# Gate and up matmuls with both token halves for each weight tile, in two sets of four PSUM banks, once all eight chunks are normed

## The chip, the cores and the metric

The program runs on all 8 cores of one Trainium2 chip, each core with the same instructions and its own share of the tokens. Cores 2b and 2b+1 take batch b; each of the two owns every other block of 128 tokens, eight blocks in all, so 1024 tokens. The time of a run is the time of its slowest core in microseconds (us). Three runs of the kernel before gave 2612.27, 2614.84 and 2614.9 us.

## The reference

One transformer layer with the norm behind each residual sum:

```python
Q = x @ WQ.T + bQ                          # x is (4, 2048, 2048)
K = (x @ WK.T + bK)...                     # 4 groups of 128, tiled to 16 heads
V = (x @ WV.T + bV)...
scores = einsum('btd,bsd->bts', Q, K)      # causal, one score map over all heads
attn = softmax(scores) / sqrt(128)
x = layernorm(x + (attn @ V) @ proj)
gate = silu((x @ fp8(gate_w)) * gate_scale)    # 2048 -> 6144
up = (x @ fp8(up_w)) * up_scale
y = ((gate * up) @ fp8(down_w)) * down_scale   # 6144 -> 2048
x = layernorm(x + y)
```

fp8(w) is w rounded to e4m3. The kernel rounds the float32 weights itself, and carries each activation as a high and a low bf16 (or float16) part, so that every product takes two matmuls.

## The kernel before

**Stages.** TensorE (PE in the profile) works through projections and attention up to 550.7 us, through gate and up to 1876.8 us, and through down to 2585 us; then come the last norms and the output. In attention the core's eight blocks of tokens are called chunks, in the order n = 0 to 7. For each chunk `out_proj(n)` (lines 413 and 414) multiplies by proj; VectorE (DVE) adds the residual (`resid_norm`, line 658), takes the statistics and the reciprocal root; ScalarE (ACT) in `normalize` (lines 815 and 816) writes the normed chunk as bf16 `XH` and as float32 `RES`; VectorE in `x_low` (line 665) makes the low part `XL`; and SyncE (SP) in `turn_x` (lines 259 and 260) issues two transposing transfers into `XT`, each of which adds 16 to the semaphore `s_xt` (shown as normed_turned). So `s_xt` is 128 once four chunks are in place and 256 once all eight are.

**Gate and up.** There are 48 tiles `ic` of 128 inner features, each with a gate weight tile and an up weight tile of 128 x 2048 (`GA`, `UA` for even `ic`, `GB`, `UB` for odd). The tokens are split into two halves `h` of 512. One entry (ic, h) of the list `SEQ` is a gate group and an up group of 32 matmuls each: 16 steps `d`, two matmuls a step (high and low part of the tokens, lines 454 and 455) with the same 128 x 128 weights. The list begins (0,0), (1,0), (0,1), (1,1), and from tile 2 on takes h = 0 and h = 1 of each tile in turn. Half 0 reads chunks 0 to 3, half 1 reads chunks 4 to 7. Entry number sq uses the PSUM banks 2(sq mod 4) and 2(sq mod 4)+1, and so comes back to them four entries later.

**Around it.** For each entry ScalarE makes the silu of the gate bank (line 845), and VectorE in `make_f` (lines 705, 707, 709) multiplies it with the up bank into `FF` (semaphore `s_fu`, f_made) and splits that into `FH` or `FR` (semaphore `s_F`, f_split). Behind the second half of a tile VectorE rounds the two weight tiles of tile ic+2 (`round_job`, four instructions, lines 496 to 502); SyncE loads them ahead (`load_ws`). Tiles from 20 on are stored to memory and read back in down. In the last four entries VectorE also rounds the first eight weight tiles of down, two behind each `make_f` (`round_down`, lines 496 to 502 again, on 128 x 512). VectorE, ScalarE and SyncE each work in the order of their program.

**Down.** It has four column quarters `hq`. In each, PE goes through 40 steps, one weight tile against the eight chunks' banks (lines 480, 481), then finishes bank by bank with the last eight weight tiles (lines 490, 491). In the first step the bank of chunk c waits for `s_fu` at 93 + c//2, that is for the FF of the last four entries in turn. SyncE issues the weight tiles `RAW` of down, at most four ahead of VectorE; the ninth stands in its queue behind the store of the last f tile and six loads of stored f tiles, the first two of which wait for that store.

Of the kernel before, what the change touches and what calls it, by code (L numbers as in the profile page):

```python
# [34 lines left out]
DC, IC = D // 128, I // 128  # L35
# [24 lines left out]
NCHUNK = 8  # L60
LQ = [7 - n for n in range(NCHUNK)]
NGR = [(lq + 2) // 2 for lq in LQ]
G0 = [sum(NGR[:n]) for n in range(NCHUNK + 1)]

SEQ = [(0, 0), (1, 0), (0, 1), (1, 1)] + [(ic, h) for ic in range(2, IC) for h in range(2)]
SEQ_NO = {s: i for i, s in enumerate(SEQ)}
NSEQ = len(SEQ)
JOBS = [(m, ic) for ic in range(2, IC) for m in range(2)]
# [9 lines left out]
def build_program():  # L78
# [38 lines left out]
    XT = at("XT", [128, 8, 4096], BF16, KV_OFF)  # L117
# [37 lines left out]
             for i in range(NHOME)]  # L155
# [9 lines left out]
    BANK = [es.enter_context(nc.psum_tensor(f"BANK{i}", [128, 512], F32)) for i in range(8)]  # L165
# [24 lines left out]
    s_S, s_mk, s_negm, s_exp, s_p1, s_p2, s_rz = (sem("score_done"), sem("score_masked"), sem("negmax"), sem("exp_done"),  # L190
                                                  sem("p_hi"), sem("p_lo"), sem("rowscale"))
    s_pt = [[sem(f"p_turned{i}_{g}") for g in range(4)] for i in range(2)]
    s_Z, s_z1, s_z2 = sem("pv_done"), sem("z_hi"), sem("z_lo")
    s_ztr = [sem(f"z_turned{i}") for i in range(2)]
    s_P, s_res, s_ln, s_xn, s_xl, s_xt = (sem("out_proj_done"), sem("resid_added"), sem("ln_stats"), sem("normed"),
                                          sem("normed_lo"), sem("normed_turned"))
# [3 lines left out]
    s_q, s_G, s_U, s_sg, s_fu, s_F = (sem("weight_rounded"), sem("gate_done"), sem("up_done"), sem("silu_done"),  # L200
                                      sem("f_made"), sem("f_split"))
# [150 lines left out]
    def tensor_program(e):  # L352
# [77 lines left out]
                out_proj(n - 1)  # L430
        out_proj(NCHUNK - 1)

        for sq, (ic, h) in enumerate(SEQ):
            for m, done in ((0, s_G), (1, s_U)):
                bank = BANK[2 * (sq % 4) + m]
                if sq >= 4:
                    e.wait_ge(s_fu, sq - 3)
                elif m == 0:
                    e.wait_ge(s_xt, 32 * (4 if h == 0 else 8))
                    if sq == 2:  # L440
                        e.wait_ge(s_z1, NCHUNK)
                    elif sq == 3:
                        e.wait_ge(s_res, 4 * NCHUNK)
                    else:
                        e.wait_ge(s_exp, G0[NCHUNK])
                if ic < 2:
                    e.wait_ge(s_q0, 2 * ic + m + 1)
                else:
                    e.wait_ge(s_q, 2 * (ic - 2) + m + 1)
                w = GU[ic % 2][m]  # L450
                k0 = 4 if h == 0 else 0
                for d in range(DC):
                    lw = w[:, d * 128:d * 128 + 128]
                    e.matmul(bank[:], lw, XT[:, k0:k0 + 4, d * 128:d * 128 + 128], start=d == 0, stop=False)  # L454
                    mm = e.matmul(bank[:], lw, XT[:, k0:k0 + 4, 2048 + d * 128:2048 + d * 128 + 128], start=False, stop=d == DC - 1)  # L455
                mm.then_inc(done, 1)

        def f_tile(hq, i):
            if i < NHOME:
# [3 lines left out]
        for hq in range(4):  # L463
            for ix in range(NIOUT):
# [8 lines left out]
                for c in range(8):  # L473
# [7 lines left out]
                    mm = e.matmul(BANK[c][:], f[:, 1, cs], WD[t % NOUT][:], start=False, stop=False)  # L481
                mm.then_inc(s_Dt, 1)
            for c in range(8):
                cs = slice(c * 128, c * 128 + 128)
                for ix in range(NIOUT, IC):
# [5 lines left out]
                    mm = e.matmul(BANK[c][:], f[:, 1, cs], WD[t % NOUT][:], start=False, stop=ix == IC - 1)  # L491
# [29 lines left out]
    def vector_program(e):  # L521
# [171 lines left out]
        def make_f(sq):  # L693
            ic, h = SEQ[sq]
            f = FHOME[ic] if ic < NHOME else FR[ic % 2]
            hs = slice(512 * h, 512 * h + 512)
            if ic >= NHOME + 2 and h == 0:
                e.wait_ge(s_fs[ic % 2], 16 * ((ic - NHOME) // 2))
            if ic == 4 and h == 0:
                for n in range(2):  # L700
                    e.wait_ge(s_xst[n], 16 * 4)
            e.wait_ge(s_U, sq + 1)
            e.wait_ge(s_sg, sq + 1)
            ff = FF[sq % 2]
            e.scalar_tensor_tensor(ff[:], BANK[2 * (sq % 4) + 1][:], USC[:, ic:ic + 1], SG[sq % 2][:], MUL, MUL).then_inc(s_fu, 1)  # L705
            e.wait_ge(s_fu, sq + 1)
            e.tensor_copy(f[:, 0, hs], ff[:])
            e.drain()
            e.tensor_tensor(f[:, 1, hs], ff[:], f[:, 0, hs], SUB).then_inc(s_F, 1)
# [8 lines left out]
        job = 0  # L718
        for sq, (ic, h) in enumerate(SEQ):
            make_f(sq)  # L720
# [30 lines left out]
    def scalar_program(e):  # L751
# [60 lines left out]
        def normalize(n):  # L812
            e.wait_ge(s_ln, n + 1)
            need(e, s_xt, 32 * n)
            e.activation(XH[:], RES[n % 2][:], AF.Identity, bias=NMR[n % 2], scale=RSTD[n % 2])
            e.activation(RES[n % 2][:], RES[n % 2][:], AF.Identity, bias=NMR[n % 2], scale=RSTD[n % 2]).then_inc(s_xn, 1)
# [24 lines left out]
        normalize(NCHUNK - 1)  # L841
        for sq, (ic, h) in enumerate(SEQ):
            e.wait_ge(s_G, sq + 1)
# [41 lines left out]
    with nc.Block() as blk:  # L885
        @blk.tensor
        def _(eng):
            tensor_program(eng)

        @blk.vector  # L890
        def _(eng):
            vector_program(eng)

        @blk.scalar
        def _(eng):
            scalar_program(eng)

        @blk.gpsimd
        def _(eng):
            gpsimd_program(eng)  # L900

        @blk.sync
        def _(eng):
            sync_program(eng)
# [55 lines left out]
```

## Time and profile before

| | |
|---|---|
| median of three runs | 2614.84 us |
| the profiled execution | 2612.16 us |
| span of its slowest core (core 7) | 2610.6 us |
| spans of the other cores | 2589.0 to 2605.6 us |
| PE, VectorE, ScalarE busy | 93%, 61%, 9% of the span |
| granted TensorE clock, mean of a core | 0.967 to 0.971 of full speed |

The span runs from the first to the last instruction of the slowest core; 1.6 us of the execution lie outside it. A busy PE is not PE at its peak, since a matmul's recorded 379 ns overlap the next one's: where matmuls follow each other, the distance between two starts is what counts. Clock 1.00 is 2.4 GHz and clock 0.50 is 1.2 GHz.

### The profile page before, as it was taken

How to read it: one execution, taken by the hardware profiler on the slowest of the kernel's cores; microseconds unless marked ns; L12 is line 12 of the kernel's file. 1: busy time of each engine (PE TensorE's matmuls, PEld its weight loads, DVE VectorE, ACT ScalarE, POOL GpSimd, SP SyncE). 2: the span in 40 equal slices, each digit the busy share in tenths (PEclk: the TensorE clock that was granted, in tenths of full speed). 3: DMA queues.
4: the chain of work that ended last, by engine and by line, in shares of the span. 5: the costliest groups of instructions: out<-in, count | busy, mean ns of one | idle time of the engine just before them, and what ended most of it. 6: DMA issues, size and time to landing. Idle time of an engine off the chain costs nothing.

```text
span 2610.6 us, 30684 instructions; the slowest of 8 cores (2589.0 to 2610.6 us)
## 1 busy us (share of the span) xinstructions
PE 2425.9 (93%) x11056; PEld 1088.3 (42%) x11056; DVE 1602.7 (61%) x2253; ACT 228.0 (9%) x326; POOL 24.9 (1%) x50
## 2 busy tenths in 40 slices
PE   7998687589999999999999999999999899999996
PEld 3443233234444444444444444444444343443442
DVE  7765646647566565565665665655565846657567
ACT  2221222220000000000000000000000000000002
POOL 0000000000000000000000000000000000000000
PEclk9999798889999999999999999999999999999998
DMA  8776566662222122122232232222297255275373
GB/s 232 208 202 204 161 157 145 167 168 91 71 70 92 65 81 81 65 97 97 89 104 90 92 110 83 103 97 73 88 321 228 69 170 193 57 219 161 93 230 142
DMA packets 162885, 343.78 MB, mean 132 GB/s; under 512 B 73120, under 2 KB 73168, under 8 KB 145968
## 3 DMA queue, kind: packets, MB, share of 16 engines
q1 hardware_dynamic: 157744, 314.10, 39.8%
q0 software_dynamic: 4992, 27.72, 3.1%
q8 instruction: 90, 1.47, 0.2%
q14 instruction: 59, 0.48, 0.1%
HBM read 290.91 MB, written 35.65 MB: 125 GB/s over the span
## 4 chain that ended last, share of the span: by engine, by line
PE 77%; DMA 7%; DVE 7%; SPq 3%; issue 2%; DVEq 2%; ACT 1%; POOL 0%; ACTq 0%; POOLq 0%
PE BANK L455 25%; PE BANK L454 25%; PE BANK L480 11%; PE BANK L481 10%; DMA STG<-wq 2%; DMA STG<-prj 1%; DMA prj_sc<-PSPL 1%; DVEq L497 1%; SPq L259 1%; PE BANK L373 1%; PE BANK L374 1%; DMA PT<-P 1%; DVE TMP L739 1%; DMA STG<-x_t 1%; DMA XT<-XL 1%
## 5 line engine op out<-in xcount | busy, mean ns | idle before, releaser
L705 DVE SCALAR_TENSOR_TENSOR FF<-BANK,USC,SG 128x512 f32<-128x512 f32 x96 | 71.8, 748 | 489.1 <-PE BANK L455 489.1
L480 PE MATMUL BANK<-WD,FR 128*128 128x512 bf16 x896 | 339.6, 379 | 0.0
L481 PE MATMUL BANK<-WD,FR 128*128 128x512 bf16 x896 | 339.6, 379 | 0.0
L454 PE MATMUL BANK<-XT,GA 128*128 128x512 bf16 x768 | 291.1, 379 | 0.0
L455 PE MATMUL BANK<-XT,GA 128*128 128x512 bf16 x768 | 291.1, 379 | 0.0
L454 PE MATMUL BANK<-XT,UA 128*128 128x512 bf16 x768 | 291.1, 379 | 0.0
L455 PE MATMUL BANK<-XT,UA 128*128 128x512 bf16 x768 | 291.1, 379 | 0.0
L454 PE MATMUL BANK<-XT,GB 128*128 128x512 bf16 x768 | 291.1, 379 | 0.0
L455 PE MATMUL BANK<-XT,GB 128*128 128x512 bf16 x768 | 291.1, 379 | 0.0
L454 PE MATMUL BANK<-XT,UB 128*128 128x512 bf16 x768 | 291.1, 379 | 0.0
L455 PE MATMUL BANK<-XT,UB 128*128 128x512 bf16 x768 | 291.1, 379 | 0.0
L500 DVE TENSOR_TENSOR WS<-WS,MQ 128x2048 f32<-128x2048 f32 (+1 forms) x98 | 220.3, 2248 | 7.3
L496 DVE TENSOR_SCALAR MD<-RAW 128x512 uint16<-128x512 uint16 x192 | 81.0, 422 | 196.1 <-DMA RAW<-down 195.8
L845 ACT ACTIVATE SG<-BANK,GSC 128x512 f32<-128x512 f32 x96 | 66.1, 689 | 1243.6 <-PE BANK L455 1243.6
L480 PE MATMUL BANK<-WD,FH 128*128 128x512 bf16 x384 | 148.1, 386 | 11.2 <-DVE TMP L739 11.2
L373 PE MATMUL BANK<-X,WKA 128*128 128x512 f16 x256 | 100.8, 394 | 54.7 <-DVE X L535 39.4
L481 PE MATMUL BANK<-WD,FH 128*128 128x512 bf16 x384 | 148.1, 386 | 0.0
L500 DVE TENSOR_TENSOR RAW<-RAW,MD 128x512 f32<-128x512 f32 x192 | 132.9, 692 | 14.8 <-issue 0.7
L502 DVE TENSOR_TENSOR WD<-RAW,MD 128x512 bf16<-128x512 f32 x192 | 133.0, 693 | 14.3
L481 PEld LDWEIGHTS BANK<-WD,FR 128*128 128x128 bf16 x896 | 87.7, 98 | 105.7
L480 PEld LDWEIGHTS BANK<-WD,FR 128*128 128x128 bf16 x896 | 87.7, 98 | 105.7
L496 DVE TENSOR_SCALAR MQ<-WS 128x2048 uint16<-128x2048 uint16 (+1 forms) x98 | 117.8, 1202 | 10.4 <-DMA WS<-up 5.3
(124 smaller groups left out, 2816.7 us busy)
## 6 DMA issues: line engine op xcount, KB each, us to landing
FR<-f_sc SPq DMA_DIRECT2D x112, 512.0 KB, 4.6
RAW<-down SPq DMA_DIRECT2D x192, 256.0 KB, 4.2
WS<-gate SPq DMA_DIRECT2D x47, 1024.0 KB, 4.9
WS<-up SPq DMA_DIRECT2D x47, 1024.0 KB, 4.9
STG<-x_t SPq DMA_DIRECT2D x64, 256.0 KB, 5.8
STG<-wq SPq DMA_DIRECT2D x64, 256.0 KB, 4.8
STG<-prj SPq DMA_DIRECT2D x64, 256.0 KB, 3.9
f_sc<-FR SPq DMA_DIRECT2D x28, 512.0 KB, 2.6
```

The costliest lines, as they stand in the source:

```text
L259: e.dma_start(out=xt[:, 0], in_=XH[:], transpose=True).then_inc(s_xt, 16)
L373: e.matmul(bank[c][:], wa[:, d, cs], X1[:, d, :], start=d == 0, stop=False)
L374: mm = e.matmul(bank[c][:], wb[:, d, cs], X2[:, d, :], start=False, stop=d == DC - 1)
L454: e.matmul(bank[:], lw, XT[:, k0:k0 + 4, d * 128:d * 128 + 128], start=d == 0, stop=False)
L455: mm = e.matmul(bank[:], lw, XT[:, k0:k0 + 4, 2048 + d * 128:2048 + d * 128 + 128], start=False, stop=d == DC - 1)
L480: e.matmul(BANK[c][:], f[:, 0, cs], WD[t % NOUT][:], start=ix == 0, stop=False)
L481: mm = e.matmul(BANK[c][:], f[:, 1, cs], WD[t % NOUT][:], start=False, stop=False)
L496: e.tensor_scalar(m.bitcast(U16), hi16(raw), 0x7F80, 0x0040, AND, OR)
L500: e.tensor_tensor(raw, raw, m, ADD)
L502: return e.tensor_tensor(out, raw, m, SUB)
L705: e.scalar_tensor_tensor(ff[:], BANK[2 * (sq % 4) + 1][:], USC[:, ic:ic + 1], SG[sq % 2][:], MUL, MUL).then_inc(s_fu, 1)
L845: e.activation(SG[sq % 2][:], BANK[2 * (sq % 4)][:], AF.Silu, scale=GSC[:, ic:ic + 1]).then_inc(s_sg, 1)
```

## The change

`SEQ` becomes plain: tile by tile, half 0 and half 1. In the PE program the loop runs over tiles. For each weight tile there are two banks, one for each half, and each step `d` issues four matmuls with the same weights: high and low of half 0, then high and low of half 1. Even tiles use banks 0 to 3, odd tiles banks 4 to 7. The first gate group waits for all eight chunks (`s_xt` at 256) and for everything that still reads one of the eight banks; from tile 2 on a group waits for both FF of the tile two before it. The two groups of a weight tile end two matmuls apart, and each still signals its own end. The programs of the other engines are unchanged in text; those that walk through `SEQ` take entries 1 and 2 in exchanged order.

```diff
-SEQ = [(0, 0), (1, 0), (0, 1), (1, 1)] + [(ic, h) for ic in range(2, IC) for h in range(2)]
+SEQ = [(ic, h) for ic in range(IC) for h in range(2)]
...
-        for sq, (ic, h) in enumerate(SEQ):
+        for ic in range(IC):
             for m, done in ((0, s_G), (1, s_U)):
-                bank = BANK[2 * (sq % 4) + m]
-                if sq >= 4:
-                    e.wait_ge(s_fu, sq - 3)
+                banks = [BANK[2 * ((2 * ic + h) % 4) + m] for h in range(2)]
+                if ic >= 2:
+                    e.wait_ge(s_fu, 2 * ic - 2)
                 elif m == 0:
-                    e.wait_ge(s_xt, 32 * (4 if h == 0 else 8))
-                    if sq == 2:
-                        e.wait_ge(s_z1, NCHUNK)
-                    elif sq == 3:
-                        e.wait_ge(s_res, 4 * NCHUNK)
-                    else:
-                        e.wait_ge(s_exp, G0[NCHUNK])
+                    e.wait_ge(s_xt, 32 * 8)
+                    e.wait_ge(s_exp, G0[NCHUNK])
+                    e.wait_ge(s_z1, NCHUNK)
+                    e.wait_ge(s_res, 4 * NCHUNK)
...
                 w = GU[ic % 2][m]
-                k0 = 4 if h == 0 else 0
                 for d in range(DC):
                     lw = w[:, d * 128:d * 128 + 128]
-                    e.matmul(bank[:], lw, XT[:, k0:k0 + 4, d * 128:d * 128 + 128], start=d == 0, stop=False)
-                    mm = e.matmul(bank[:], lw, XT[:, k0:k0 + 4, 2048 + d * 128:2048 + d * 128 + 128], start=False, stop=d == DC - 1)
-                mm.then_inc(done, 1)
+                    for h in range(2):
+                        k0 = 4 if h == 0 else 0
+                        e.matmul(banks[h][:], lw, XT[:, k0:k0 + 4, d * 128:d * 128 + 128], start=d == 0, stop=False)
+                        mm = e.matmul(banks[h][:], lw, XT[:, k0:k0 + 4, 2048 + d * 128:2048 + d * 128 + 128],
+                                      start=False, stop=d == DC - 1)
+                        if d == DC - 1:
+                            mm.then_inc(done, 1)
```

Now PE's program where out_proj ends and gate begins (`PJ` is proj, `ZT` the turned attention output). Before:

```order
L413 MATMUL BANK7<-PJ_97,ZT1_96 128x512
L414 MATMUL BANK7<-PJ_97,ZT1_96 128x512
L454 MATMUL BANK0<-XT_51,GA_102 128x512 [waits normed_turned,exp_done,early_weight_rounded]
L455 MATMUL BANK0<-XT_51,GA_102 128x512
L454 MATMUL BANK0<-XT_51,GA_102 128x512
L455 MATMUL BANK0<-XT_51,GA_102 128x512
L454 MATMUL BANK0<-XT_51,GA_102 128x512
L455 MATMUL BANK0<-XT_51,GA_102 128x512
```

After; lines 454 and 455 have become 452 and 453:

```order
L413 MATMUL BANK7<-PJ_97,ZT1_96 128x512
L414 MATMUL BANK7<-PJ_97,ZT1_96 128x512
L452 MATMUL BANK0<-XT_51,GA_102 128x512 [waits normed_turned,exp_done,z_hi,resid_added,early_weight_rounded]
L453 MATMUL BANK0<-XT_51,GA_102 128x512
L452 MATMUL BANK2<-XT_51,GA_102 128x512
L453 MATMUL BANK2<-XT_51,GA_102 128x512
L452 MATMUL BANK0<-XT_51,GA_102 128x512
L453 MATMUL BANK0<-XT_51,GA_102 128x512
```

The first gate matmul keeps its place right behind out_proj, but has two more things to wait for, and the wait for normed_turned, which is for 128 before, is for 256. The banks alternate every two matmuls.

PE's program where up ends and down begins (`UB` is the last up weight tile, `FH8` and `WD0` the first f and weight tile of down). Before:

```order
L454 MATMUL BANK7<-XT_51,UB_105 128x512
L455 MATMUL BANK7<-XT_51,UB_105 128x512
L454 MATMUL BANK7<-XT_51,UB_105 128x512
L455 MATMUL BANK7<-XT_51,UB_105 128x512
L454 MATMUL BANK7<-XT_51,UB_105 128x512
L455 MATMUL BANK7<-XT_51,UB_105 128x512
L480 MATMUL BANK0<-WD0_143,FH8_118 128x512 [waits down_rounded,f_split,f_made]
L481 MATMUL BANK0<-WD0_143,FH8_118 128x512
```

After:

```order
L452 MATMUL BANK7<-XT_51,UB_105 128x512
L453 MATMUL BANK7<-XT_51,UB_105 128x512
L452 MATMUL BANK5<-XT_51,UB_105 128x512
L453 MATMUL BANK5<-XT_51,UB_105 128x512
L452 MATMUL BANK7<-XT_51,UB_105 128x512
L453 MATMUL BANK7<-XT_51,UB_105 128x512
L480 MATMUL BANK0<-WD0_143,FH8_118 128x512 [waits down_rounded,f_split,f_made]
L481 MATMUL BANK0<-WD0_143,FH8_118 128x512
```

Before, bank 5 (half 0) was finished 64 matmuls earlier and the row shows only bank 7; after, banks 5 and 7 end within two matmuls of each other, right ahead of down. The order of VectorE's, ScalarE's and SyncE's instructions at this place is the same in both kernels.

## Rows read from the trace of the kernel before

**Rows 1.** The page on PE: busy us, share, instructions.

```profile
PE 2425.9 (93%) x11056; PEld 1088.3 (42%) x11056; DVE 1602.7 (61%) x2253; ACT 228.0 (9%) x326; POOL 24.9 (1%) x50
```

**Rows 2.** The slowest core's span and mean granted TensorE clock.

```profile
core 7: 2610.6 us, clock 0.967
```

**Rows 3.** The page's chain that ended last, by engine.

```profile
PE 77%; DMA 7%; DVE 7%; SPq 3%; issue 2%; DVEq 2%; ACT 1%; POOL 0%; ACTq 0%; POOLq 0%
```

**Rows 4.** Windows: us, each engine's busy us (count), PEclk, DMA share, GB/s.

```profile
542.00:544.00 2.00, 2.00 (x6) 0.76 (x5) 0.52 (x1) 1.38 (x1) 0.07 (x1) 0.50 0.00 0
600.00:900.00 300.00, 300.00 (x1392) 136.02 (x1391) 190.17 (x159) 14.52 (x22) 0.00 (x0) 1.00 0.24 82
1890.00:2000.00 110.00, 110.00 (x511) 49.85 (x510) 66.57 (x129) 0.00 (x0) 0.00 (x0) 1.00 0.90 286
2000.00:2600.00 600.00, 554.72 (x2502) 246.45 (x2500) 392.76 (x787) 13.69 (x7) 0.00 (x0) 0.96 0.48 150
```

**Rows 5.** PE's waits from 1050 us on: us in total, times, longest.

```profile
PE BANK L490 <- DVE WD L502: 18.9, 9, 3.6
PE BANK L480 <- DVE TMP L739: 11.2, 3, 3.8
```

**Rows 6.** PE's timeline into gate/up: start, us, engine, line, [idle before].

```profile
541.32 0.59 PE L413 MATMUL BANK<-PJ,ZT 128*128 128x512 f16 x1 [7.81 <-DMA ZT<-Z]
...
546.39 0.38 PE L413 MATMUL BANK<-PJ,ZT 128*128 128x512 f16 x1
...
550.70 0.38 PE L454 MATMUL BANK<-XT,GA 128*128 128x512 bf16 x1
```

**Rows 7.** PE's timeline: the first matmul of down.

```profile
1876.78 0.38 PE L480 MATMUL BANK<-WD,FH 128*128 128x512 bf16 x1
```

**Rows 8.** Timelines of DVE, ACT, SP: the norm of the last chunk.

```profile
550.97 0.69 DVE L658 TENSOR_TENSOR RES<-RES,BANK 128x512 f32<-128x512 f32 x1 [0.24 <-PE BANK L414]
555.75 2.10 ACT L815 ACTIVATE XH<-RES,SM 128x2048 bf16<-128x2048 f32 x1 [12.37 <-DVE SM L519]
559.93 2.29 DVE L665 TENSOR_TENSOR XL<-RES,XH 128x2048 bf16<-128x2048 f32 x1 [4.33 <-ACT RES L816]
562.30 4.23 SPq L259 DMA_TRANSPOSE XT<-XH  x1
566.57 1.59 SPq L260 DMA_TRANSPOSE XT<-XL  x1
```

**Rows 9.** Transfers issued from 568 to 569 us, with us to landing.

```profile
XT<-XL SPq DMA_TRANSPOSE x1, 4.5
```

**Rows 10.** DVE's timeline: two weight roundings, and the f behind them.

```profile
594.80 1.22 DVE L496 TENSOR_SCALAR MQ<-WS 128x2048 uint16<-128x2048 uint16 x1
...
601.63 1.23 DVE L496 TENSOR_SCALAR MQ<-WS 128x2048 uint16<-128x2048 uint16 x1
...
608.28 0.75 DVE L705 SCALAR_TENSOR_TENSOR FF<-BANK,USC,SG 128x512 f32<-128x512 f32 x1
```

**Rows 11.** DVE's timeline from the last f on.

```profile
1877.12 0.75 DVE L705 SCALAR_TENSOR_TENSOR FF<-BANK,USC,SG 128x512 f32<-128x512 f32 x1 [7.29 <-PE BANK L455]
...
1879.09 0.42 DVE L496 TENSOR_SCALAR MD<-RAW 128x512 uint16<-128x512 uint16 x1
...
1881.32 0.42 DVE L496 TENSOR_SCALAR MD<-RAW 128x512 uint16<-128x512 uint16 x1
...
1900.15 0.43 DVE L496 TENSOR_SCALAR MD<-RAW 128x512 uint16<-128x512 uint16 x1 [16.50 <-DMA RAW<-down]
...
1904.95 0.43 DVE L496 TENSOR_SCALAR MD<-RAW 128x512 uint16<-128x512 uint16 x1 [2.47 <-DMA RAW<-down]
```

**Rows 12.** PE's timeline: two short waits in down, and the clock behind them.

```profile
2024.94 0.59 PE L490 MATMUL BANK<-WD,FH 128*128 128x512 bf16 x1 [3.65 <-DVE WD L502]
...
2060.66 0.38 PE L480 MATMUL BANK<-WD,FH 128*128 128x512 bf16 x1 [3.74 <-DVE TMP L739]
...
2062.01 0.63 PE L480 MATMUL BANK<-WD,FH 128*128 128x512 bf16 x1
```

## The prediction

> **What bounds the kernel now.** I read the page first: PE is busy for 2425.9 us, 93% of the span [rows 1], on the slowest core, core 7, whose span is 2610.6 us [rows 2]. The chain of waits that ended last lies on PE for 77% [rows 3]. So the end of the kernel moves with PE, if PE is also free of waits where the change acts. For that I took the windows: from 600 to 900 us PE is busy for all 300 us at a granted clock of 1.00, VectorE for 190, and the DMA engines for 24% of their time [rows 4]. The first gate matmul starts at 550.70 us [rows 6], the first down matmul at 1876.78 us [rows 7]; between them lie 48 x 2 x 2 x 32 = 6144 matmuls. (1876.78 - 550.70) / 6144 = 215.8 ns from start to start. A pass of 512 columns at 2.4 GHz takes 213.3 ns, so there is no wait in this stage, and at most 6144 x 2.5 ns = 15.4 us to be had from it. The reader is to see that gate/up has no stall which the change could take away; what can move are its two ends.
>
> **The way in.** Before, PE goes from out_proj to gate without a gap, since half 0 needs chunks 0 to 3 alone. Now the first gate matmul waits for chunk 7. Its path, all of it unchanged work, stands in the timelines [rows 8]: the last residual sum starts at 550.97, the statistics release ScalarE at 555.75, the low part starts on VectorE at 559.93, and SyncE issues the two transposing transfers at 562.30 and 566.57. The second takes 4.5 us from issue to landing [rows 9], so chunk 7 is in place at 571.07. From a landing to the matmul behind it I allow 0.2 us, an estimate of the size of the 0.24 us that VectorE idles ahead of that sum, released by PE [rows 8]. PE starts at 571.3 instead of 550.7: 20.6 us. The other waits added at this place (exp, z, residual) end by 551.7, the end of that last sum, and cost nothing. Behind the waiting matmul stands all the rest of PE's program, and nobody can fill in for it: the first f needs gate and up.
>
> An idle PE also comes back slow. After 7.81 us of idleness it resumes at 541.32 with records of 0.59 us, at a granted clock of 0.50, that is 1.2 GHz, and only at 546.39, 12 matmuls later, are the records back at 0.38 us [rows 4, 6]. That is 12 x (422 - 216) ns = 2.5 us lost. After 20.6 us of idleness I expect the same loss. The way in: 20.6 + 2.5 = 23.1 us; the bounds are 20 (no loss of clock, landing at once) and 26 (issuing the second transfer takes 4.23 us as for the first and not 1.59, so 2.6 more).
>
> **The 48 tiles.** One tile is 128 matmuls, 27.6 us, in both kernels. Of VectorE's work a tile has two f's of 1.97 us each (1877.12 to 1879.09) [rows 11] and two roundings of 6.83 and 6.65 us (594.80 to 601.63 to 608.28) [rows 10], 17.4 us. Before, the first f came in the middle of the tile, now both come at its end: the order stays, the waits move. Queued behind them are the roundings for tile ic+2. The gate weights are ready 3.94 + 6.83 = 10.8 us after the tile's end and are wanted 27.6 us after it; the up weights after 17.4 us, wanted at 41.4. So 16.8 us or more of cover is left, and the banks of two tiles before are read 25 us ahead of their next use. Silu comes in the middle of a tile and has 13.8 us. Loads and stores of SyncE behind the f move by 2 us, under the same cover. Cost: nothing. If the cover were gone, PE would wait once a tile, and 48 waits of 1 us would be 48 us.
>
> Nor do I book a gain for four uses of each loaded weight. There are as many weight loads as matmuls, 11056 each, in the kernel before, though it uses each tile's weights twice in a row [rows 1], and the change issues the same number of matmuls. In down, every matmul has other weights and the bank changes every two matmuls, as it now does in gate/up: from 1890 to 2000 us PE still does 511 matmuls in 110 us, 215 ns each, at clock 1.00 [rows 4]. So neither the loads nor the changing bank set the pace. The Trainium skill says of the weights (TensorE: Matmul & The Clock Gate, "Step-by-step: what each phase is for") that load and matmul are split so that one can "load once and matmul repeatedly". By this page alone one might book a gain for the reuse; that would be the sum of rival 3 below. The row of down, which has none of that reuse, has the same pace, and the sum goes by the row.
>
> **The way out.** The last up groups of both halves end together, so VectorE finds both last f's to make at the end. Its order is f(47,0), two roundings for down, f(47,1), two roundings. Before, f(47,0) and its two roundings were done 7 us ahead of the end (the 7.29 us of idleness before 1877.12), and f(47,1) started at 1877.12, 0.34 us after down's first matmul. Now f(47,0) can start two matmuls earlier, at 1876.69, and takes 1.97; each rounding takes 2.23 (1879.09 to 1881.32) [rows 11]. f(47,1) starts at 1876.69 + 1.97 + 2 x 2.23 = 1883.12, its FF is there 0.75 later at 1883.87, and PE goes on 0.15 after that, at 1884.02. What waits is the thirteenth matmul of down, chunk 6; the twelve ahead of it end at 1876.78 + 12 x 0.2158 = 1879.37. Wait: 4.65 us, and the clock falls again. In down a wait of 3.65 us is followed by 0.59 us records, and after one of 3.74 us the records turn to 0.63 us 1.35 us later [rows 12]; so I book 2.4 us for the clock, near the 2.5 from above. The way out: 4.65 + 2.4 = 7.05 us, from 4.7 (clock stays) up.
>
> The second thing behind f(47,1) is SyncE's queue: the last store, the loads of f, then the ninth down weight. It moves by 1883.12 - 1877.12 = 6.0 us. Before, that weight landed at 1900.15 and was rounded by 1902.4, with PE at step nine at 1876.78 + 8 x 3.45 = 1904.4; the tenth was rounded from 1904.95 to 1907.2 and wanted at 1907.9 [rows 11]. Slack is thus 2.0 and 0.7 us. PE itself moves by 7.05, so the transfers moving 6.0 stay ahead. Should the clock not fall, PE moves 4.65 and the tenth weight is late by 6.0 - 4.65 - 0.7 = 0.65.
>
> **Down and the tail** are unchanged and start later as a whole. PE's waits there, 18.9 and 11.2 us [rows 5], are for weights whose loads wait for PE's own steps, and for the bank read-outs; they move along.
>
> **Sum.** 23.1 + 0 + 7.05 = 30.2 us. The profiled execution took 2612.16 us (the span of 2610.6 and 1.6 around it): 2642.4. It lies 2.7 us under the median of the three runs, 2614.84; on that the sum gives 2645. I take 2644, 1.1% more than before. 0.2%, about 5 us, is what a measurement of this kernel can tell from no change.
>
> **Rivals.**
> 1. The transfers at the start of down collide. For it: the ninth weight landed only after VectorE had idled 16.5 us for it [rows 11], and the DMA engines are 90% busy from 1890 us on [rows 4]. Against: all of them move together. If the tenth to twelfth weights come 2 us later each, 6 us are added: 2650. Chance 8%.
> 2. Not slower: down gives the delay back. PE waits 30.1 us there [rows 5], and from 2000 to 2600 us VectorE works 393 us of 600 and the DMA engines 48% [rows 4]. If the weights came by their own timetable and not by PE's, they would be there when PE comes 30 us later, and the result would be 2612.2 + 30.2 - 30.1 = 2612 on the profiled execution, 2615 on the median. It decides from the point where the loads of the last weights of a quarter run ahead of PE. Against it: SyncE's queue holds loads of f that wait for PE's steps, and the 3.65 us wait on a rounding comes at each quarter's change. Chance 3%. With the pace of gate/up at the full 213.3 ns as well, 2615 - 15 = 2600; chance 1%.
> 3. The pace alone rises (a gain from the reuse): 2644 - 15 = 2629. Against it the pace of down. Chance 2%.
> 4. Changing banks makes the clock fall within gate/up. If it fell once a tile at 2.5 us, 48 x 2.5 = 120 us: 2764. Against it: clock 1.00 in down with a bank change every two matmuls [rows 4]. Chance 1%. The Trainium skill has this rule (TensorE: Matmul & The Clock Gate, "A second HAM failure mode: psum-queue depth-cycling"): a kernel that cycles its PSUM banks each iteration has small idle gaps between groups, and its clock swings. Down's row at 1.00 does not bear it out where no gaps arise, and the way out is the one place here with a gap.
>
> My forecast as above has 85%; its own range is 2638 to 2649: 4.7 to 8 us for the way out, 20 to 24 for the way in, and 2 us between runs. With rival 1 the range becomes 2636 to 2651. Faster by over 0.2%: 1%; within 0.2%: 3%; slower: 96%.
>
> **What would show it.** In the profile after: an idle time of about 20 us ahead of the first gate matmul, released by the transposing transfer; half clock for some 5 us behind it; 1326 us and the clock's 2.5 from there to the first down matmul, with no idle time; one wait of 4 to 5 us at the seventh bank of down, released by the FF of VectorE, with records of 0.59 us behind; the waits of down as before. The prediction is wrong if gate/up takes over 3 us less or more than that, if a wait comes at each tile, or if down is shorter than before by more than a few us.

## The result and the profile after

The changed kernel takes 2641.8 us (median of six runs) against 2614.9 us for the kernel before in the same comparison. The ratio is 1.0097, with a 95% interval of 1.0069 to 1.0126: 25 us slower, between 18 and 33. One execution in each six, and some of those in the experiments, ran in a slower state of the chip, with the cores of a die at a lower granted clock: the medians include them, the ratios do not. The prediction said 2644 us, with 2638 to 2649 as its own range and 2636 to 2651 with rival 1. The profiled execution took 2633.15 us, the span of its slowest core is 2631.6 us.

The page of the changed kernel, its part on engines, the chain by line, and two of the costliest groups (busy us, mean ns of one | idle before it, released by):

```profile
PE 2430.7 (92%) x11056; PEld 1089.4 (41%) x11056; DVE 1602.3 (61%) x2253; ACT 222.4 (8%) x326; POOL 24.8 (1%) x50
...
PE BANK L452 25%; PE BANK L453 25%; PE BANK L480 10%; PE BANK L481 10%; DMA STG<-prj 1%; DMA prj_sc<-PSPL 1%; DMA STG<-x_t 1%; DMA STG<-wq 1%; DVEq L497 1%; SPq L259 1%; DMA XT<-XL 1%; SPq L251 1%; DVE TMP L739 1%; SPq L252 1%; DVE ACC L741 1%
...
L452 PE MATMUL BANK<-XT,GA 128*128 128x512 bf16 x768 | 292.7, 381 | 20.1 <-DMA XT<-XL 20.1
...
L480 PE MATMUL BANK<-WD,FH 128*128 128x512 bf16 x384 | 150.7, 392 | 15.7 <-DVE TMP L739 11.2
```

The count of matmuls and of weight loads is what it was in [rows 1]. New are the idle time of 20.1 us in the gate group and 4.5 of the 15.7 us ahead of line 480 in down. PE's timeline of core 1, the slowest, at the way into gate/up and at the way out (start, us, engine, line, idle before):

```profile
542.56 0.38 PE L414 MATMUL BANK<-PJ,ZT 128*128 128x512 f16 x1
...
563.05 0.58 PE L452 MATMUL BANK<-XT,GA 128*128 128x512 bf16 x1 [20.11 <-DMA XT<-XL]
563.43 0.63 PE L453 MATMUL BANK<-XT,GA 128*128 128x512 bf16 x1
...
568.49 0.38 PE L453 MATMUL BANK<-XT,GA 128*128 128x512 bf16 x1
...
1891.77 0.38 PE L480 MATMUL BANK<-WD,FH 128*128 128x512 bf16 x1
...
1899.01 0.38 PE L480 MATMUL BANK<-WD,FH 128*128 128x512 bf16 x1 [4.49 <-DVE FF L705]
1899.67 0.63 PE L481 MATMUL BANK<-WD,FH 128*128 128x512 bf16 x1
...
1902.65 0.57 PE L480 MATMUL BANK<-WD,FH 128*128 128x512 bf16 x1
1903.06 0.38 PE L481 MATMUL BANK<-WD,FH 128*128 128x512 bf16 x1
```

PE finishes out_proj, idles until the last low part is turned, resumes with records of 0.6 us and is back at 0.38 us after 5.4 us. The last row of [rows 6] has become the second row here. At the way out, after twelve matmuls of down, PE idles for 4.49 us ahead of the thirteenth, and soon behind it has slow records once more, until 1902.65. The windows of the same core show the clock in both places, and that nothing changed between them (us, each engine's busy us, clock, DMA share, GB/s); the second and the last row answer to [rows 4]:

```profile
564.00:566.00 2.00, 2.00 (x7) 0.60 (x6) 0.00 (x0) 0.00 (x0) 0.00 (x0) 0.50 0.99 414
600.00:900.00 300.00, 300.00 (x1391) 135.99 (x1390) 178.60 (x151) 13.93 (x22) 0.00 (x0) 1.00 0.23 78
1900.00:1902.00 2.00, 2.00 (x6) 0.73 (x5) 1.77 (x5) 0.00 (x0) 0.00 (x0) 0.50 0.49 197
1905.00:2015.00 110.00, 110.00 (x511) 49.90 (x510) 63.98 (x124) 0.00 (x0) 0.00 (x0) 1.00 0.86 289
```

VectorE's timeline at the way out explains the second wait (FF is the buffer of an f, MD and RAW belong to a weight rounding):

```profile
1891.67 0.75 DVE L705 SCALAR_TENSOR_TENSOR FF<-BANK,USC,SG 128x512 f32<-128x512 f32 x1 [14.66 <-PE BANK L453]
...
1893.64 0.42 DVE L496 TENSOR_SCALAR MD<-RAW 128x512 uint16<-128x512 uint16 x1
...
1895.88 0.42 DVE L496 TENSOR_SCALAR MD<-RAW 128x512 uint16<-128x512 uint16 x1
...
1898.12 0.74 DVE L705 SCALAR_TENSOR_TENSOR FF<-BANK,USC,SG 128x512 f32<-128x512 f32 x1
```

It had been idle for 14.66 us; then the f of half 0, two roundings, and only after them the f of half 1, 6.35 us after down's first matmul. In [rows 11] that distance is 0.34 us.

PE's waits from 1050 us on (us in total, times, longest), to be read beside [rows 5]:

```profile
PE BANK L490 <- DVE WD L502: 16.3, 9, 2.9
PE BANK L480 <- DVE TMP L739: 11.2, 3, 3.7
PE BANK L480 <- DVE FF L705: 4.5, 1, 4.5
```

**Stage by stage.** For every core I read from the traces where out_proj's last matmul starts, where the first gate matmul starts, where the first down matmul starts, and the span. The medians of the eight cores, in us, with the kernels of the experiments below:

| kernel | to out_proj's last | to first gate | gate to down | down to end |
|---|---|---|---|---|
| before | 545.5 | 0.2 | 1326.1 | 731.8 |
| changed | 538.5 | 20.4 | 1328.5 | 738.1 |
| both_ends_old | 537.6 | 1326.3 together | | 733.2 |
| in_old | 544.4 | 1326.3 together | | 738.9 |
| out_old | 537.1 | 20.4 | 1328.4 | 735.1 |
| vector_order | 537.2 | 20.3 | 1327.9 | 733.2 |
| wait_only | 538.4 | 20.1 | 1327.9 | 732.5 |
| kept_busy | 541.7 | 20.5 | 1326.1 | 738.8 |
| look_ahead | 539.5 | 0.2 | 1326.1 | 713.0 |
| look_and_order | 543.1 | 0.2 | 1326.1 | 691.2 |

The values are good to 0.1 or 0.2 us, as cores 2 and 4 lack the record of down's first matmul. The three stages that the change touches give 20.2 + 2.4 + 6.3 = 28.9 us, inside the measured 18 to 33. The first column is the same program in all of them, and yet it moves between profiles, and by 14 to 29 us between the cores of one. The slowest cores of the two profiled executions left out_proj at 550.5 (before) and 542.6 us (after). That chance of 8 us is why the two spans lie 21 us apart and not 29.

### The profile page after: what moved, and what is told of

Read it like the earlier page. It is cut to its first block, busy times and chain, and to the rows that moved or that the text cites. A ratio compares the mean times of both kernels' runs of the same rounds, so it can differ in the third digit from the quotient of the medians.

```text
span 2631.6 us, 30496 instructions; the slowest of 8 cores (2614.8 to 2631.6 us)
## 1 busy us (share of the span) xinstructions
PE 2430.7 (92%) x11056; PEld 1089.4 (41%) x11056; DVE 1602.3 (61%) x2253; ACT 222.4 (8%) x326; POOL 24.8 (1%) x50
## 4 chain that ended last, share of the span: by engine, by line
PE 76%; DMA 7%; DVE 7%; SPq 4%; issue 3%; DVEq 3%; ACT 1%; POOL 0%; ACTq 0%; POOLq 0%
PE BANK L452 25%; PE BANK L453 25%; PE BANK L480 10%; PE BANK L481 10%; DMA STG<-prj 1%; DMA prj_sc<-PSPL 1%; DMA STG<-x_t 1%; DMA STG<-wq 1%; DVEq L497 1%; SPq L259 1%; DMA XT<-XL 1%; SPq L251 1%; DVE TMP L739 1%; SPq L252 1%; DVE ACC L741 1%
## 5 line engine op out<-in xcount | busy, mean ns | idle before, releaser
L452 PE MATMUL BANK<-XT,GA 128*128 128x512 bf16 x768 | 292.7, 381 | 20.1 <-DMA XT<-XL 20.1
L480 PE MATMUL BANK<-WD,FH 128*128 128x512 bf16 x384 | 150.7, 392 | 15.7 <-DVE TMP L739 11.2
```

Source lines behind the costliest of these rows:

```text
L452: e.matmul(banks[h][:], lw, XT[:, k0:k0 + 4, d * 128:d * 128 + 128], start=d == 0, stop=False)
L480: e.matmul(BANK[c][:], f[:, 0, cs], WD[t % NOUT][:], start=ix == 0, stop=False)
```

## Experiments

The ratios are those of the runs against the kernel before on the same chip, with their 95% intervals. They are wide against 5 us, so each verdict below rests on the stages and waits of all eight cores too.

**both_ends_old: only the middle as changed.** The loop of before for tiles 0 and 1, the changed loop for 2 to 46, the last tile by halves:

```diff
-        for sq, (ic, h) in enumerate(SEQ):
+        for sq, (ic, h) in enumerate(SEQ[:4]):
...
+        for ic in range(2, IC - 1):
...
+        ic = IC - 1
+        for h in range(2):
+            for m, done in ((0, s_G), (1, s_U)):
+                e.wait_ge(s_fu, 2 * ic + h - 3)
...
```

> Tiles 0, 1 and 47 run by halves as in the kernel before; tiles 2 to 46 run both halves for each weight tile as in the changed kernel. Two-ends theory (all of the cost lies at the way in and the way out, the 45 tiles between cost and gain nothing): time within 0.2% of before (ratio 0.998 to 1.002), no wait of PE ahead of gate, 1326 us from the first gate to the first down matmul, about 732 us from there to the end. Rival, the middle counts: with a gain from four uses of each weight it is up to 45 x 128 x 2.5 ns = 14 us faster (ratio 0.9945); with a cost of changing banks or of both f's coming together it is slower than before by more than 5 us.

Ratio 0.9998 (0.9970 to 1.0025). From the last matmul of out_proj to down it is 1326.3 us, what the kernel before takes (0.2 + 1326.1), and no core waits at either end. So 45 tiles of the new loop cost and gain nothing: four matmuls in a row on the same weights do not come closer together than two, nor does the change of banks push them apart. No load of weights is saved by it either: every matmul has its own in both kernels, 11056 of each, so what fewer loads would bring is not tested here. Against the gain of 14 us the stage is the sharper witness: it agrees on 0.1 us. Down to end is 733.2 us on the median and 730.7 to 737.1 over the cores, with the same program as before: this stage is not the same to the microsecond from one profile to the next.

**in_old: tiles 0 and 1 by halves, the rest changed** (the first two loops above, the second up to `IC`).

> Only tiles 0 and 1 run by halves as before; the rest, the last tile too, as changed. Two-ends theory: the wait of 20 us ahead of gate and the half clock behind it are gone, the wait of 4.5 us in down's first step stays with its half clock: 6 to 7 us over before (ratio 1.002 to 1.003), gate to down 1326 us, down to end about 738 us. Rival, the way out costs nothing on the whole because down gives it back: within 0.1% of before, with down to end at 732 us.

Ratio 1.0015 (0.9988 to 1.0042), a little under the forecast, and too wide to tell it from zero. The trace tells: on each of the eight cores PE waits 4.5 us in down's first step, and down to end is 738.9 us against 731.8 (734.7 to 739.4 over the cores, against 729.2 to 734.3). The rival falls; down gives nothing back.

**out_old: only tile 47 by halves** (the changed kernel with the last part of the first diff).

> Only tile 47 runs by halves as before; all else as changed. Two-ends theory: wait of 20 us ahead of gate and 2.5 us of half clock stay (gate to down 1328.5 us), the wait at down's seventh bank is gone and down to end is back at about 732 us: 22 to 23 us over before (ratio about 1.0087), 6 us under the changed kernel. Rival, the stall moves to the ninth weight of down, whose transfer is late anyway: down to end stays at 736 or more.

Ratio 1.0105 (1.0044 to 1.0165). The 20.4 us ahead of gate and the 1328.4 us are as forecast, and from 1850 to 1960 us no core waits at all: the stall at the seventh bank is gone and none has come in its place. Down to end is 735.1 us, not 732. The cores lie between 730.6 and 738.3, in the kernel before between 729.2 and 734.3; the 3 us are thus not from down's first steps. On the six cores whose records of down are complete, this stage can be taken apart by the distances between starts: the waits take 32.9 us (mean of the cores) in the kernel before and 32.5 here, the matmuls at half clock behind the waits lose 11.0 us there and 13.1 here. So what is over is half clock behind the waits at the quarters' changes. From profile to profile, in kernels with the same down, that loss lies between 11.0 and 13.1 us on the mean of these cores; it is not shown to belong to the edit.

**vector_order: VectorE makes both last f's first.**

```diff
-            if sq >= NSEQ - 4:
+            if NSEQ - 4 <= sq < NSEQ - 2:
                 round_down(2 * (sq - NSEQ + 4))
                 round_down(2 * (sq - NSEQ + 4) + 1)
+        for t in range(4, 8):
+            round_down(t)
```

> The changed kernel, but VectorE makes both last f's first and rounds the down weights 4 to 7 after them. Theory that the way out is VectorE's order (two roundings between the two f's), not that both groups end together: the wait at the seventh bank shrinks from 4.5 us to 0.3 us or less, since the second FF is ready 2.4 us after down's first matmul and the seventh bank is wanted at 2.6 us; the clock does not fall there; down to end at 732 to 733 us, 5 to 6 us under the changed kernel. Rival, the four roundings pushed behind come too late for down's steps 4 to 7: the first of them ends at about 6 us and is wanted at 13.8 us, so no wait is expected there; a rival wait would show at the fifth step.

Ratio 1.0077 (1.0043 to 1.0112), down to end 733.2 us against 738.1 (729.8 to 739.6 over the cores). VectorE on core 1, where down's first matmul starts at 1895.08:

```profile
1894.99 0.75 DVE L705 SCALAR_TENSOR_TENSOR FF<-BANK,USC,SG 128x512 f32<-128x512 f32 x1 [14.66 <-PE BANK L453]
...
1896.95 0.74 DVE L705 SCALAR_TENSOR_TENSOR FF<-BANK,USC,SG 128x512 f32<-128x512 f32 x1
...
1898.91 0.42 DVE L496 TENSOR_SCALAR MD<-RAW 128x512 uint16<-128x512 uint16 x1
```

The second FF is there at 1897.7, the seventh bank is wanted at 1897.7, and its matmul starts at 1897.84, some 0.2 us late. On three cores PE waits 0.4 to 0.9 us for the ninth or the tenth down weight instead, as on core 2 for the ninth:

```profile
1914.30 0.38 PE L480 MATMUL BANK<-WD,FH 128*128 128x512 bf16 x1 [0.90 <-DVE WD L502]
```

So the way out is VectorE's order: with it put right, the 4.5 us wait is gone on all cores while PE's new order stays.

**wait_only: the kernel before, with the wait alone.**

```diff
-                    e.wait_ge(s_xt, 32 * (4 if h == 0 else 8))
+                    e.wait_ge(s_xt, 32 * 8)
```

> The kernel before in every order, with one constant changed: the first gate group waits for all eight normed chunks (256) instead of four (128). Theory that the wait alone is the price of the way in: a wait of 20.2 us ahead of gate released by the last transposing transfer, then half clock (2.4 us more from gate to down: 1328.5), down to end as before at about 732: 22 to 23 us over before (ratio 1.0087). Rival, the new order of matmuls carries part of it: less than 20 us, or a span that differs from out_old's by more than its noise.

Ratio 1.0064 (1.0030 to 1.0098). On core 7:

```profile
567.28 0.59 PE L454 MATMUL BANK<-XT,GA 128*128 128x512 bf16 x1 [19.78 <-DMA XT<-XL]
```

20.1 us to the first gate matmul, 1327.9 us from there, 732.5 us from down on. The wait alone makes the whole way in; the new order of the matmuls has no part in it. The ratio gives 17 us, with 8 to 26 as its interval, and the stages give 19.9 + 1.8 + 0.7 = 22.4. The ratio lies under out_old's 1.0105, but inside its interval.

**kept_busy: 90 extra matmuls in the idle time.** They are no part of the result.

```diff
                 elif m == 0:
+                    if ic == 0:
+                        e.wait_ge(s_xt, 32 * 4)
+                        e.wait_ge(s_exp, G0[NCHUNK])
+                        e.wait_ge(s_q0, 1)
+                        for k in range(90):
+                            e.matmul(BANK[0][:], GU[0][0][:, 0:128], XT[:, 4:8, 0:128], start=True, stop=True)
                     e.wait_ge(s_xt, 32 * 8)
```

> The changed kernel with 90 extra matmuls (19.4 us at full pace) ahead of the wait for the last chunk, on data already there, into a bank that the first gate group then clears; they are no part of the result. Theory that 2.4 us of the way in are the clock that falls in the idle time: no half clock behind the wait, gate to down at 1326 us, end 2.4 us under the changed kernel, while the wait itself (the extra matmuls and what is left idle) stays 20.2 us in sum. Rival, the extra matmuls delay the normed chunk through memory traffic or the clock comes down anyway: start of gate later than 20.4 us after out_proj's last matmul, or 1328.5 us again.

Ratio 1.0081 (1.0057 to 1.0105). On core 0 the extra matmuls and the first two of gate:

```profile
548.87 19.59 PE L444 MATMUL BANK<-XT,GA 128*128 128x512 bf16 x90
...
569.20 0.38 PE L458 MATMUL BANK<-XT,GA 128*128 128x512 bf16 x1 [0.74 <-DMA XT<-XL]
569.41 0.38 PE L459 MATMUL BANK<-XT,GA 128*128 128x512 bf16 x1
```

Gate starts at the full pace, and gate to down is 1326.1 us on the median and 1326.3 at most, where it is 1327.7 to 1328.9 in the changed kernel. The 2.4 us are the clock, shown by taking them away. The start itself does not move (20.5 us): filling the wait does not shorten it.

The same run has the wait at the way out as the changed kernel has it, and shows how little the size of the clock's loss is fixed. On core 3:

```profile
1876.45 0.59 PE L486 MATMUL BANK<-WD,FH 128*128 128x512 bf16 x1 [4.49 <-DVE FF L711]
...
1882.63 0.38 PE L487 MATMUL BANK<-WD,FH 128*128 128x512 bf16 x1
```

Fifteen matmuls take 6.2 us here where the full pace needs 3.2, a loss of 2.9 us; over the cores of this run it is 1.4 to 2.9 us behind the same wait of 4.49 us.

**look_ahead: why a late start is carried to the end.**

```diff
-                if freed + 6 > t:
+                if freed + 8 > t:
```

> The kernel before with one number changed: SyncE takes up the reload of a freed f slot 8 steps, not 6, behind it, so that the last two down weights of a quarter are issued ahead of the load that waits for PE's last step. Theory of the prediction (the waits at the quarter changes are for weights whose loads stand behind a wait for PE's own steps, which is why a late start is carried to the end): the 17 to 19 us of waits for rounded weights at the four quarter ends shrink to under 5, with the half clock behind three of them; 15 to 22 us faster than before (ratio 0.992 to 0.994). Rival, those waits are the memory's or VectorE's pace: they stay within 3 us of 18 in sum, and the ratio is 0.999 to 1.001.

Ratio 0.9907 (0.9874 to 0.9939), down to end 713.0 us against 731.8. PE's waits from 1050 us on, core 0:

```profile
PE BANK L480 <- DVE TMP L739: 12.9, 5, 3.8
PE BANK L490 <- DVE WD L502: 2.4, 1, 2.4
```

The waits for rounded weights, 17.1 to 20.8 us a core in the kernel before, are 0.5 to 4.1 us. The ratio gives 24 us, a little over the forecast; the stage gives 18.8, inside it. The memory's pace was not the limit: the weights stood in SyncE's queue behind a load that waited for PE. A wait that hangs on PE's own steps starts later when PE does, which is in keeping with a late start not being absorbed in down.

**look_and_order: the read-outs at a quarter's end too.** With the edit of look_ahead:

```diff
                 if hq < 3:
-                    round_down((hq + 1) * IC + c)
+                    if c < 4:
+                        round_down((hq + 1) * IC + c)
+                    elif c == 7:
+                        for t in range(4, 8):
+                            round_down((hq + 1) * IC + t)
```

> look_ahead, and at the end of a quarter VectorE puts off the roundings of the next quarter's weights 4 to 7 until it has read out the eighth bank. Theory that the 3.7 us waits for a read-out at each new quarter come from VectorE taking 4.4 us a bank, of which 2.2 is a rounding, against PE's 3.45: the three waits of 3.7 us vanish with the half clock behind two of them, 11 to 15 us more than look_ahead: 28 to 36 us faster than before (ratio 0.986 to 0.989). Rival, the roundings that are put off make PE wait at the fifth step of the next quarter instead: 3 us or less gained over look_ahead.

2570.5 us, ratio 0.9815 (0.9772 to 0.9859), 48 us under the kernel before and faster than both kernels of this case. Core 5, the slowest, has one kind of wait left from 1050 us on:

```profile
PE BANK L490 <- DVE WD L502: 2.0, 3, 0.9
```

The gain over look_ahead is 713.0 - 691.2 = 21.8 us by the stages, where I expected 11 to 15. I had counted the read-out waits of the kernel before, 11.2 us; under look_ahead they are 12.9 to 14.1, as smaller waits come ahead of the long ones. The rest is half clock behind them, as in look_ahead's core 3, where one resumes with a slow record:

```profile
2036.00 0.59 PE L480 MATMUL BANK<-WD,FH 128*128 128x512 bf16 x1 [3.83 <-DVE TMP L739]
```

On the six cores with complete records, the distances between starts say how the gain splits: the waits fall from 17.9 to 2.5 us, and the loss by half clock falls from 6.8 us to nothing. I had booked 11.2 for the first and the half clock behind two waits for the second.

## Why the prediction held, and where it was off

- **Gate/up has no stall to take away.** Held. The stage is 1326.1 us in every kernel that enters it without a pause, in the old order and in the new.
- **The way in.** I said 20.6 us of idleness; it is 20.2 (20.4 less the 0.2 of a pitch), 19.9 to 20.6 over the cores. The path is the one of [rows 8]. On core 1 the first of the two transfers took 3.41 us to issue and not 4.23. wait_only shows that the wait alone makes it.
- **The clock behind it.** 2.5 us said, 2.4 measured on the median, shown by kept_busy. That the size came out so closely is in part luck: over the cores it is 1.4 to 2.8 us behind the same wait. The Trainium skill (TensorE: Matmul & The Clock Gate, "Why this matters for your kernels") asks for no long idle gaps between bursts of matmuls, since the clock comes down in them. By this case's rows that holds behind the 20 us wait, at a price of 2.4 us, while the wait itself costs eight times as much.
- **The 48 tiles.** Nothing said, nothing measured. both_ends_old shows it. Four matmuls in a row on the same weights, which a reader might expect to pay, are worth 0.0 us; the pace of down, where each matmul loads another tile [rows 4], had told so.
- **The way out.** The wait was worked out from start to start as 4.65 us: the thirteenth matmul of down was due at 1891.77 + 12 x 0.2158 = 1894.36 and came at 1899.01, which is 4.65. The clock term was too large: 2.4 us booked, 1.7 measured (the eleven matmuls from 1899.01 to 1903.06 take 4.05 us and not 2.37; 1.4 to 1.7 over the cores). The prediction took its size from the way in, where PE resumes at half clock. Here the clock fell only after PE had resumed: the record at 1899.01 is a fast one, as the one at 2060.66 in [rows 12], records of 0.63 us follow, and the next at 0.38 us starts at 1903.06. The length of the wait does not decide the size: in kept_busy the same wait cost up to 2.9 us. What does is not shown; a range of 1.4 to 2.9 us is what these runs support for such a term.
- **SyncE's queue behind the last f.** With the clock down PE stays behind the weights, as said: no core of the changed kernel waits for the ninth or tenth weight. In vector_order, where PE is not held up, three cores wait 0.4 to 0.9 us, two for the ninth and one for the tenth. That is the small slack which the prediction found, 2.0 us there and 0.7 at the tenth, read from one core; it named only the tenth as late. Core 0 of the kernel before waits for the tenth already, 0.35 us.
- **Down gives nothing back.** Held, within 1 us. On the six cores with complete records the waits in down, from start to start, are 32.9 us before and 31.7 after without the new one. look_ahead shows what the larger part of them hung on: the waits for rounded weights in [rows 5] were for transfers queued behind PE's own steps.
- **The sum.** 30.2 us said, 28.9 by the stages, 25 (18 to 33) by the runs. The profiled executions alone, 2612.16 and 2633.15, would have said 21: the slowest core's attention ended 8 us earlier in the second.
- **The rivals.** No collision at the start of down (rival 1), no gain of pace (3), no clock falling in gate/up (4), nothing absorbed (2).

## What to carry to other kernels

When work is regrouped so that two results come at once and not in turn, look at what the engine that takes them over does between them: here two roundings between two f's cost 4.65 us and half clock behind, and moving them leaves waits of 0.9 us at most, on three cores. A wait that the old order covered with half of the data has its full latency as its price (20 us for a norm, two passes of ScalarE, one of VectorE and a transposing transfer); putting more matmuls on the same weights in a row bought nothing: each had its own load before and after, and they came every 215.8 ns either way. And a queue that holds loads behind a wait for the engine they feed can keep that engine waiting at every turn: taking two steps more of look-ahead and putting four roundings off was worth 48 us, more than the whole change in question.

## What was not expected of the hardware

The clock after a wait of 4.5 us came down on some cores before PE resumed and on others after it. In the changed kernel the first record behind the same wait of 4.49 us is 0.58 us on cores 2 and 4 and 0.38 or 0.39 on the other six. What half clock cost behind that wait was 1.4 to 1.7 us in that kernel and up to 2.9 us in kept_busy, and 1.4 to 2.8 us behind the wait of 20 us. And the attention stage, which is the same program in all kernels here, ended between 522.7 and 558.1 us over cores and profiles, a spread of 35 us that is larger than the effect of the change; only stages measured within a core could show a term of 2 or 6 us.
